# Message-passing layer: the remainder of a three-way bf16 split formed by TensorE as identity products in PSUM

### What does this kernel compute?

```python
out_deg = maximum(segment_sum(ones, src), 1.0)
t1 = x @ W1
msg = t1[src] + (x[src] * x[dst]) @ W2
msg = msg / (sqrt(out_deg[src]) * sqrt(out_deg[dst]))[:, None]
embed = where(in_cnt > 0, t1 + segment_sum(msg, dst), 0) + b
embed = leaky_relu(embed, 0.01)
embed = embed / maximum(norm(embed, axis=1), 1e-12)
out = layernorm(x + embed)
```

### Which lines change?

The remainder (scaled value less its first part) is no longer a VectorE subtraction into SBUF. TensorE adds, in PSUM, an fp32r identity times the high half, the same identity times the low half, and a bf16 minus-identity times the first part, two blocks (512 columns) at a time. ScalarE builds the two identities, one instruction each, ahead of the edge tables; ScalarE's middle part and VectorE's last part read the remainder from PSUM. VectorE casts the first part of chunks 2, 5 and 8 in ScalarE's place. There are four stage buffers, the first chunk has three blocks and the last four, and both engines' orders are set anew.

```diff
-X_CHUNKS = ((0, 2), (2, 8), ... (38, 44), (44, 49))
-STAGE = 3
+X_CHUNKS = ((0, 3), (3, 9), ... (39, 45), (45, 49))
+FIRST_BY_VECTOR = (2, 5, 8)
+STAGE = 4
...
-            rest = sb1("rest", [P, 2, BX, D], F32)
...
+            banks = ps1("banks", [P, 6, 512])
+            rest_ps = banks[:, :, :].rearrange("p (r k) (two d) -> p r (k two) d", r=2, two=2)
...
-                        nc.vector.tensor_tensor(rest[:, c % 2, 0:b1 - b0, :], xs[:, b0:b1, :],
-                                                stage[:, c % STAGE, 0:b1 - b0, 0:D], ALU.subtract).then_inc(s_r, 1)
...
+                    def first_part(c):
+                        b0, b1 = X_CHUNKS[c]
+                        if c >= STAGE:
+                            dve.wait_ge(s_ystore[c % STAGE], c // STAGE * 16)
+                        nc.vector.tensor_copy(stage[:, c % STAGE, 0:b1 - b0, 0:D], xs[:, b0:b1, :]).then_inc(s_p0v, 1)
...
+                    high_half(0)
                     for c in range(CHUNKS):
-                        remainder(c)
-                        high_half(c)
+                        low_half(c)
+                        if c + 1 < CHUNKS:
+                            high_half(c + 1)
+                            if c + 1 in FIRST_BY_VECTOR:
+                                first_part(c + 1)
                         if c >= 1:
                             last_part(c - 1)
-                        low_half(c)
                     last_part(CHUNKS - 1)
...
+                    nc.scalar.activation(minus_i[:, :], ident[:, :], ACT.Copy, scale=-1.0).then_inc(s_identr, 1)
+                    nc.scalar.copy(ident_r[:, :], ident[:, :]).then_inc(s_identr, 1)
...
                     scaled(0)
+                    scaled(1)
                     first_part(0)
                     for c in range(CHUNKS):
-                        if c + 1 < CHUNKS:
-                            scaled(c + 1)
+                        if c + 1 < CHUNKS and c + 1 not in FIRST_BY_VECTOR:
                             first_part(c + 1)
-                        middle_part(c)
+                        if c >= 1:
+                            middle_part(c - 1)
+                        if c + 2 < CHUNKS:
+                            scaled(c + 2)
+                    middle_part(CHUNKS - 1)
...
+                    def remainder(c):
...
+                        pe.wait_ge(s_low, c + 1)
...
+                        if c >= 2:
+                            pe.wait_ge(s_p2, c - 1)
+                        for b in range(b0, b1, 2):
+                            to = min(b + 2, b1)
+                            into = rest_ps[:, c % 2, b - b0:to - b0, :]
+                            for half in range(HALVES):
+                                nc.tensor.matmul(into, ident_r[:, :], yp[:, b:to, half * D:(half + 1) * D],
+                                                 start=(half == 0), stop=False)
+                            last = nc.tensor.matmul(into, minus_i[:, :], stage[:, c % STAGE, b - b0:to - b0, 0:D],
+                                                    start=False, stop=True)
+                        last.then_inc(s_r, 1)
```

More of the change, by code:

```diff
@@ L31 @@
 HALVES = 2
-X_CHUNKS = ((0, 2), (2, 8), (8, 14), (14, 20), (20, 26), (26, 32), (32, 38), (38, 44), (44, 49))
-STAGE = 3
+X_CHUNKS = ((0, 3), (3, 9), (9, 15), (15, 21), (21, 27), (27, 33), (33, 39), (39, 45), (45, 49))
+FIRST_BY_VECTOR = (2, 5, 8)
+STAGE = 4
 HT = 16
@@ L137, in build @@
         s_ya = sem("s_ya"); s_p0 = sem("s_p0"); s_r = sem("s_r"); s_p1 = sem("s_p1"); s_p2 = sem("s_p2")
-        s_high = sem("s_high")
+        s_high = sem("s_high"); s_low = sem("s_low"); s_identr = sem("s_identr"); s_p0v = sem("s_p0v")
         s_differ = sem("s_differ"); s_bits = sem("s_bits"); s_pairs1 = sem("s_pairs1"); s_half = sem("s_half")
@@ L181, in build @@
             ones = sb1("ones", [1, P], F32)
+            ident_r = sb1("ident_r", [P, P], F32R)
+            minus_i = sb1("minus_i", [P, P], BF16)
             thr_i = sb1("thr_i", [P, SETS], I32)
@@ L215, in build @@
             stage = sb1("stage", [P, STAGE, BX, PARTS * D], BF16)
-            rest = sb1("rest", [P, 2, BX, D], F32)
             def ps1(name, shape):
                 return ph1.enter_context(nc.psum_tensor(name, shape, F32))
[L222 to L226, removed]
+            banks = ps1("banks", [P, 6, 512])
+            base_ps, hist_ps, below_ps, step_ps = (banks[:, i, :] for i in range(4))
+            wt_ps = banks[:, 4:6, :]
+            rest_ps = banks[:, :, :].rearrange("p (r k) (two d) -> p r (k two) d", r=2, two=2)
             turns = (FIRST_TURNS + LATER_TURNS * HIST_GROUPS)[:HIST_GROUPS]
@@ L435, in high_half @@
                         b0, b1 = X_CHUNKS[c]
+                        dve.wait_ge(s_ya, c + 1)
                         nc.vector.tensor_copy(yp[:, b0:b1, 0:D], xs[:, b0:b1, :]).then_inc(s_high, 1)
+                    def first_part(c):
[3 more added lines that the diff above has]
+                        nc.vector.tensor_copy(stage[:, c % STAGE, 0:b1 - b0, 0:D], xs[:, b0:b1, :]).then_inc(s_p0v, 1)
                     def low_half(c):
@@ L441, in low_half @@
                         nc.vector.tensor_tensor(yp[:, b0:b1, D:HALVES * D], xs[:, b0:b1, :],
[L442 to L448, removed]
-                        nc.vector.tensor_tensor(rest[:, c % 2, 0:b1 - b0, :], xs[:, b0:b1, :],
-                                                stage[:, c % STAGE, 0:b1 - b0, 0:D], ALU.subtract).then_inc(s_r, 1)
+                                                yp[:, b0:b1, 0:D].bitcast(F32), ALU.subtract).then_inc(s_low, 1)
                     def last_part(c):
@@ L454, in last_part @@
                         dve.wait_ge(s_p1, c + 1)
-                        nc.vector.tensor_tensor(stage[:, c % STAGE, 0:b1 - b0, 2 * D:3 * D], rest[:, c % 2, 0:b1 - b0, :],
+                        nc.vector.tensor_tensor(stage[:, c % STAGE, 0:b1 - b0, 2 * D:3 * D], rest_ps[:, c % 2, 0:b1 - b0, :],
                                                 stage[:, c % STAGE, 0:b1 - b0, D:2 * D], ALU.subtract).then_inc(s_p2, 1)
+                    high_half(0)
                     for c in range(CHUNKS):
-                        remainder(c)
-                        high_half(c)
+                        low_half(c)
[3 more added lines that the diff above has]
+                                first_part(c + 1)
                         if c >= 1:
                             last_part(c - 1)
-                        low_half(c)
                     last_part(CHUNKS - 1)
@@ L541, in middle_part @@
                         act.wait_ge(s_r, c + 1)
-                        nc.scalar.copy(stage[:, c % STAGE, 0:b1 - b0, D:2 * D], rest[:, c % 2, 0:b1 - b0, :]
+                        nc.scalar.copy(stage[:, c % STAGE, 0:b1 - b0, D:2 * D], rest_ps[:, c % 2, 0:b1 - b0, :]
                                        ).then_inc(s_p1, 1)
                     scaled(0)
+                    scaled(1)
                     first_part(0)
                     for c in range(CHUNKS):
-                        if c + 1 < CHUNKS:
-                            scaled(c + 1)
+                        if c + 1 < CHUNKS and c + 1 not in FIRST_BY_VECTOR:
                             first_part(c + 1)
-                        middle_part(c)
+                        if c >= 1:
[3 more added lines that the diff above has]
+                    middle_part(CHUNKS - 1)
                 @block.tensor
@@ L616, in _ @@
                                      start=False, stop=True).then_inc(s_histall, 1)
+                    def remainder(c):
+                        b0, b1 = X_CHUNKS[c]
+                        by_vector = sum(k <= c for k in FIRST_BY_VECTOR)
+                        if c in FIRST_BY_VECTOR:
+                            pe.wait_ge(s_p0v, by_vector)
+                        else:
+                            pe.wait_ge(s_p0, c + 1 - by_vector)
+                        pe.wait_ge(s_low, c + 1)
+                        if c == 0:
+                            pe.wait_ge(s_identr, 2)
+                        if c >= 2:
[9 more added lines that the diff above has]
+                        last.then_inc(s_r, 1)
+                    for c in range(CHUNKS):
+                        remainder(c)
         ph2 = ExitStack()
```

### Where does the old version spend its time?

How to read it: one execution, slowest core, us unless ns; L and a number is a source line. 1 busy time by engine, 2 the same in 40 slices (tenths; PEclk the granted TensorE clock), 3 DMA queues, 4 the chain that set the end, 5 groups by cost and what they waited for, 6 DMA issues and landing times.

```text
span 951.5 us, 24443 instructions
## 1 busy us (share of the span) xinstructions
PE 784.1 (82%) x9359; PEld 646.8 (68%) x9359; DVE 740.8 (78%) x1648; ACT 507.1 (53%) x1384; POOL 630.3 (66%) x604
## 2 busy tenths in 40 slices
PE   2557454005899999999999999999999999999992
PEld 2447454003688778787788888888888888887871
DVE  9998886897486878778687787878787877787743
ACT  4958877984354545444444454445544455444430
POOL 3789995004777766767777777777767777777600
PEclk9999655555899999999999999999999999999996
DMA  9500000355555555656565665565556656565510
GB/s 311 163 10 2 3 1 1 112 202 179 159 169 170 170 164 153 179 161 181 169 181 170 180 174 166 171 177 173 167 169 177 172 161 185 167 180 162 156 29 17
DMA packets 62445, 137.76 MB, mean 145 GB/s; under 512 B 10646, under 2 KB 36308, under 8 KB 62324
## 3 DMA queue, kind: packets, MB, share of 16 engines
q0 software_dynamic: 34480, 105.55, 39.3%
q1 hardware_dynamic: 27844, 30.60, 9.6%
HBM read 120.07 MB, written 16.03 MB: 143 GB/s over the span
## 4 chain that ended last, share of the span: by engine, by line
PE 62%; POOL 11%; DVE 10%; issue 7%; ACT 5%; DMA 3%; POOLq 1%; DVEq 0%; SPq 0%; ACTq 0%
PE g_ps L931 34%; PE emb_ps L975 9%; PE win_ps L918 9%; PE grp_ps L901 7%; POOL lo_hotp L311 5%; POOL y_rows L783 4%; POOL words L286 2%; PE uvT_ps L953 2%; ACT lo_hotp L485 2%; DVE rest L449 1%; DMA y_rows<-y_parts,idx_tab 1%; DVE stage L455 1%; DMA xb<-in_x_dram 1%; ACT lo_step L491 1%; DVE yp L436 1%
## 5 line engine op out<-in xcount | busy, mean ns | idle before, releaser
L783 POOL DMA_INDIRECT y_rows<-y_parts,idx_tab x520 | 498.6, 959 | 178.9 <-issue 138.0
L931 PE MATMUL g_ps<-yp,counts 128*128 128x512 f32 x1617 | 441.1, 409 | 0.0
L816 ACT CAST counts<-win_ps 128x392 fp32r<-128x392 f32 x528 | 230.5, 489 | 295.3 <-PE win_ps L918 292.9
L931 PEld LDWEIGHTS g_ps<-yp,counts 128*128 128x128 f32 x1617 | 287.0, 190 | 48.3
L1041 DVE TENSOR_TENSOR key_hot<-iota_w,pairs 128x784 bf16<-128x784 bf16 x264 | 148.2, 562 | 135.7 <-PE win_ps L918 134.0
L918 PE MATMUL win_ps<-key_hot,lo_hot 128*128 128x98 bf16 x2112 | 142.8, 211 | 60.4 <-DVE lo_hot L1041 58.0
L1041 DVE TENSOR_TENSOR lo_hot<-iota_w,pairs 128x1024 bf16<-128x1024 bf16 x264 | 179.8, 681 | 0.0
L918 PEld LDWEIGHTS win_ps<-key_hot,lo_hot 128*128 128x128 bf16 x2112 | 110.8, 99 | 99.5 <-DVE lo_hot L1041 66.7
L311 POOL TENSOR_TENSOR lo_hotp<-iota_half,lo 128x2048 bf16<-128x2048 bf16 x28 | 102.1, 3691 | 3.5 <-PE step_ps L583 3.4
L975 PE MATMUL emb_ps<-w_sb,uvT 128*128 128x256 f32 x392 | 97.7, 393 | 2.9 <-ACT uvT L843 2.9
L901 PEld LDWEIGHTS grp_ps<-hot,y_rows 128*128 128x128 bf16 x3120 | 86.1, 96 | 17.6 <-issue 8.6
(11 more groups left out here) (150 smaller groups left out, 753.2 us busy)
## 6 DMA issues: line engine op xcount, KB each, us to landing
y_rows<-y_parts,idx_tab POOLq DMA_INDIRECT x520
y_parts<-stage SPq DMA_DIRECT2D x7, 1152.0 KB, 4.6
xs<-in_x_dram SPq DMA_DIRECT2D x1, 6144.0 KB
xb<-in_x_dram SPq DMA_DIRECT2D x48, 128.0 KB
out_dram<-emb SPq DMA_DIRECT2D x48, 128.0 KB
y_parts<-stage SPq DMA_DIRECT2D x1, 960.0 KB, 5.1
src_i<-in_src_t_dram SPq DMA_DIRECT2D x1, 784.0 KB, 4.6
w_sb<-in_L_gnn_W_dram SPq DMA_DIRECT2D x2, 256.0 KB
```

Of the source, the lines that this page charges most:

```text
L783: nc.gpsimd.indirect_dma_start(out=y_rows[:, k % RING, t, :], out_offset=None, in_=y_dram[:, :], in_offset=bass.IndirectOffsetOnAxis(ap=id ...
L816: nc.scalar.copy(counts[:, c % 2, :, i * WN:(i + 1) * WN], win_ps[:, i % 2, 0:KEYS].rearrange("p (d s) -> p s d", s=BLOCKS)).then_inc(s_cn ...
L931: last = nc.tensor.matmul(g_ps[:, c % 2, :], counts[:, c % 2, s, :], yp[:, s, :], start=(s == 0), stop=(s == BLOCKS - 1))
```

### How fast was the old version?

| | |
|---|---|
| time, median of 3 runs | 953.57 us (953.03 to 954.36) |
| the profiled execution, own time | 953.38 us |
| its span in the profile | 951.5 us |
| busy: PE / DVE / ACT / POOL | 784.1 / 740.8 / 507.1 / 630.3 us |
| 175 to 200 us: PE / DVE / ACT busy, granted clock | 0 / 25.00 / 23.37 us, 0.50 |
| 225 to 250 us: PE busy, granted clock | 18.95 us, 0.70 |
| 300 to 900 us: PE busy, granted clock | 593.82 us, 1.00 |

### What did the forecast say?

VectorE was taken to bound the stage before, ScalarE after. A gain of some 8 us, less about 0.5 and 1 to 2, plus about 0.5, left about 7 us: 946.5 us predicted, range 942.5 to 950.5.

### Faster or slower?

The kernel needs nearly the same time, 0.45% less.

The changed kernel takes 949.46 us (median of 8 runs, 947.83 to 950.98) against 953.69 us of the kernel before (8 runs, 952.31 to 956.11): a ratio of 0.9955, 95% interval 0.9942 to 0.9969, or 4.2 us.

The account below looks back on a forecast made before the run.

Parts of the forecast that it names:

- about 1 us a chunk, 8 in all: In the stage: the pace gains about 1 us a chunk, some 8 us over 49 blocks.
- the two identity instructions: On ScalarE, which was on the chain: building the two identities costs about 0.5 us against the gain.
- the longer way at the end: At the stage's end: a longer way from remainder to middle to last part, costing 1 to 2 us.
- a shorter last store: At the stage's end: a last store of four blocks instead of five gives back about 0.5 us.
- ScalarE becomes the bound: In the stage: ScalarE at about 4.8 us a chunk sets the pace, VectorE falling from 5.85 to about 4.4.
- The feared cost: TensorE in the stage: weight loads beside products, 7.4 us a chunk, stage 14 us later, 967 us; chance of slower 0.05.
- the 4.0 of the forecast: TensorE in the stage: nine products a chunk at 1.2 GHz take 4.0 us, under ScalarE's pace.
- that nearly all the stage saves comes off the end: Whole kernel: nearly all of the stage's saving, about 7 us, shortens the total time.

### Why was the prediction right, and why the gain was smaller than forecast?

The prediction was 946.5 us (942.5 to 950.5), faster; measured were 949.46 us, 0.9955 of the kernel before (0.9942 to 0.9969). Direction and range held; of about 7 us forecast, 4.2 came. The range held because it reached 4 us to either side; it had no term for the loss told below.

**Main cause of the gain: VectorE lost its remainder pass, which had set the pace of the stage.** Before, VectorE made four passes without a gap, about 5.85 us for six blocks. With the remainder put back on VectorE and everything else of the change kept (fourth buffer, chunk edges, orders, three casts moved), the kernel took 956.57 us, 0.26% slower than before the change. So without TensorE's products there is no gain; what they bring without the rest of the change was not run.

**The stage's gain was sized about right.** Forecast: about 1 us a chunk, 8 in all, less 0.5 for the two identity instructions, less 1 to 2 for the longer way at the end, plus 0.5 for a shorter last store: about 7. From first scaling to first gather the kernel before needed 58.88 and 58.90 us in two traces, the changed one 51.97 and 53.01: 5.9 to 6.9 less. The identity instructions moved ScalarE's chain ahead of the stage by 0.39 us in the trace (its next piece started 2.19 us after the start of its last step table, where it was 1.80). The shorter last store was no dependable gain: it landed 4.44 us after its issue in one trace, where the store before it had gone out 2.84 us earlier, and 6.4 in the other, where that was 1.13 us, against 5.08 in the kernel before, at 2.81 us.

**"ScalarE becomes the bound" held for the middle of the stage, not for its end.** In the middle ScalarE was busy 4.97 of 5 us and a chunk with all its three pieces took 5.33 us. In the last two chunks ScalarE stood 3.82 and 2.36 us waiting for TensorE, whose products ran at 1.2 GHz and started only when VectorE's low half was done (4.58 and 0.29 us in the second trace, where the last chunk's products ran at full clock). With the three first-part casts put back on ScalarE (about 3.75 us of work) the first gather came only 1.2 to 2.2 us later, though that kernel's time rose to 953.87 us (0.9995 of the kernel before).

**The feared cost did not come.** The strongest way to the other side was a weight load beside each product, and a stage 14 us longer. Two fp32r products of 512 columns took 0.71 us at full clock and 1.19 at half, and TensorE stood idle 3.10 us before a chunk of them. In the kernel with all casts on ScalarE a whole chunk of nine products ran at 1.2 GHz and took 4.25 us, near the 4.0 of the forecast and far from the 7.4 feared. TensorE did not pace the middle of the stage.

**The step that failed: that nearly all the stage saves comes off the end.** It took the second phase, which works through 65 groups of gathered edges, as a block that only moves. In the first traces the changed kernel led by 7.22 us at the 21st group and by 4.73 at the 23rd; in the second traces by 5.17 and 2.12. The price is paid at one place: GpSimd had issued the 22nd group's last gather on its beat, but it landed 4.16 to 4.82 us after its issue instead of 3.04 to 3.27, so TensorE waited 2.8 to 3.5 us instead of about 1.6, and after the longer wait it ran at 1.2 GHz (six dense products in 2.6 to 2.75 us instead of 1.64).

**The cause of that loss is the added instructions in TensorE's program: they moved a packet of instructions into the flight of that gather.** The kernel before with the 75 identity products added and their results unread kept its stage's length and took 955.87 us, 0.19% more, with a wait of 3.27 us at the 22nd group. With 75 products of only 8 columns in their place, at a granted clock of 0.50 and 3.29 us of work in all, it took 955.99 us, 0.27% more, with a landing of 4.46 us and a wait of 3.14. Without products in TensorE's program the wait was 1.55 to 1.63 us in three traces. So the change gains 6 to 7 us in the stage and gives back 2 to 3 in the second phase, and the short products show that it takes hardly any work of theirs. The two identity instructions on ScalarE do not do it: with the remainder put back on VectorE they were there too, and the gather landed after 3.04 us.

The DMA records of the traces show how. The Trainium skill, "Runtime: NRT & Kernel Launch", section "Instruction fetch mechanics", says that an engine's instructions come by DMA in blocks of 16 KiB (256 instructions), mostly hidden behind execution. The traces agree on the blocks: packets of 16,384 bytes, one for about 250 of TensorE's instructions. For a gather they were not hidden: in all five traces with the late gather such a packet began 1.67 to 2.06 us after its issue, 15 of its 16 marks of landing had come by 3.10 us as ever, and the last came at 4.16 to 4.82. In the traces without the products the packet had begun 0.95 to 1.38 us ahead of the issue, and the gather landed within 3.27 us. The 75 products are 150 more instructions, so the packets behind them fall elsewhere among the gathers. It is their place that counts: in the changed kernel with four groups from the 22nd on put later in TensorE's order, the products were all there, no packet was near, and the gather landed after 3.07 us. With that shift in both kernels the lead of 6.94 us at the 21st group was still 6.68 at the last, and the medians lay 6.4 us apart, though chiefly because the kernel before became 1.5 us slower.

What stays open is why one packet delays one of a gather's 16 marks by 1.1 to 1.8 us; that the two share a DMA engine would fit, but the records kept here name no engine. Also open is why the kernel with all casts on ScalarE took about 4 us more than the changed one, when its stage was at most 2.2 us longer.

### What carries over to other kernels?

Work taken off the engine that paces a stage is worth its time only until the next engine's total, and the last chunks of a pipeline follow the longest way through all engines, not the pace: price the two apart. A phase that runs behind with almost no slack between a producer (here GpSimd's gathers, 1.25 us each) and a consumer does not simply move forward: follow the lead between two traces from milestone to milestone, and it shows the place where the gain is lost. Before blaming an event hundreds of microseconds away on chance, take a second trace, and then add the suspected instructions without their work. The DMA records can then name what passes between: look for instruction packets in the flight of a late transfer.

### What did the runs show of the hardware?

- Gathers landed late where an instruction packet of 16,384 bytes began 1 to 2.5 us after their issue: after 4.2 us in the median of 280, against 3.1 us for 1,126 with no such packet near.
- The number of instructions in TensorE's program so changed the landing of a gather more than 200 us later: 3.04 to 3.27 us without the 75 products, 4.16 to 4.82 with them, even when they did next to no work (4.46); with other work put ahead of that gather's use, and the products in place, it was 3.07.
- A wait of about 1.6 us left TensorE's clock at full speed; after waits of 2.8 us and more the next six products took 2.4 to 2.9 us instead of 1.64. In the first trace the wait was 1.3 us longer and the six products behind it 1.1 us slower, so one late gather cost nearly twice the added wait.
- VectorE's last part took 1.75 us from PSUM, as from SBUF; ScalarE's middle part took 1.43 us from PSUM and 1.47 from SBUF.
